# One ring of fourteen slots in place of a ring of four and a ring of ten, with its late loads issued by SyncE

### Which function is being tuned?

```python
h = relu(layernorm(x)); x = x + L0(h, adj)     # relu([h, adj @ h] @ W.T + b)
h = relu(layernorm(x)); x = x + L1(h, adj)     # below
h = relu(layernorm(x)); x = x + L2(h, adj)     # softmax attention masked by adj
h = relu(layernorm(x)); x = x + L3(h, adj)     # scaled products and a top 4 of distances

def L1(z, dist, W, B, mu, sigma):
    h = z @ W + B
    mask = (dist < 0.5) & ~eye(N, dtype=bool)
    r = where(mask, dist, 1.0)
    sens = exp(-(1.0 / r - 1.0 / mu[0]) ** 2 / (2.0 * sigma[0] ** 2))
    return where(mask, sens, 0.0) @ h
```

### Which lines change?

Raw and worked data share one ring of fourteen slots, and every step of a unit works in place. A load waits until the matmul of the unit fourteen earlier is done, instead of the Ln waiting for the unit ten (or eight) earlier; loads from the fifteenth unit on are issued by SyncE, between its stream loads, no longer by ScalarE. LEAD goes from 8 to 9, so in the second block (b == 1) VectorE does units 3 to 8 where it did 3 to 7. The places in ScalarE's list are set anew: RESULT_AT was 3, 8, 14, 20, 26, 32, 38, 44 and is 3, 8, 14, 21, 28, 34, 40, 46; ROWS_AT was 6, 12, 18, 24, 30, 36, 42, 48 and is 6, 12, 18, 25, 32, 38, 44, 50; TURNED_AT was 7, 14, 20, 26, 32, 38, 44, 50 and is 7, 14, 20, 27, 34, 40, 46, 52. The first use of the row slots and of f2_bc by the next stage waits for other units accordingly.

```diff
--- before.py
+++ after.py
@@ -40,10 +40,9 @@
 CW = CT * BW
 DADDS = 2 * NC
 STREAMS = 4
-RAWS = 4
-PARTS = 10
-LAST_PARTS = 8
-LEAD = 8
+SLOTS = 14
+AT_ONCE = 4
+LEAD = 9
 TURN_LAG = 5
 WIDE = 6
 AHEAD = 2
@@ -51,12 +50,11 @@
 UNITS = ([(c, i) for c in range(NC - 1) for i in range(WIDE)] + [(c, WIDE) for c in range(NC - 1)]
          + [(NC - 1, i) for i in range(WIDE + 1)] + [(c, WIDE + 1) for c in range(NC)])
 NU = len(UNITS)
-PART_OF = [k % PARTS if k < 5 * PARTS else (k - 5 * PARTS) % LAST_PARTS for k in range(NU)]
-BEFORE = [max((j for j in range(k) if PART_OF[j] == PART_OF[k]), default=None) for k in range(NU)]
-LAST_OF_PART0 = max(k for k in range(NU) if PART_OF[k] == 0)
-RESULT_AT = [3, 8] + [WIDE * b + PARTS - 8 for b in range(2, NB)]
-ROWS_AT = [6] + [WIDE * b + PARTS - 4 for b in range(1, NB)]
-TURNED_AT = [7] + [WIDE * b + PARTS - 2 for b in range(1, NB)]
+IN_RAW, IN_WORK, IN_F2 = 0, 4, 12
+LAST_OF_SLOT = [max(k for k in range(NU) if k % SLOTS == u) for u in range(SLOTS)]
+RESULT_AT = [3, 8, 14, 21, 28] + [WIDE * b + 4 for b in range(5, NB)]
+ROWS_AT = [6] + [k + 4 for k in RESULT_AT[1:]]
+TURNED_AT = [7] + [k + 6 for k in RESULT_AT[1:]]
 LAST_OF = [max(k for k in range(NU) if UNITS[k][1] == i) for i in range(NB)]
 BESIDE = {0: 0, 1: 1, 3: 2, 4: 3, 6: 4, 7: 5}
 TOP = 4
@@ -193,11 +191,12 @@
             return bank(i + 1) if i < WIDE else bank(i - WIDE)
 
         def part_of(k):
-            u = PART_OF[k]
-            return Q[:, CW * u:CW * (u + 1)] if u < 8 else f2_bc[:, CW * (u - 8):CW * (u - 7)]
-
-        def raw_of(k):
-            return A[:, STREAMS + k % RAWS, :]
+            u = k % SLOTS
+            if u < IN_WORK:
+                return A[:, STREAMS + u, :]
+            if u < IN_F2:
+                return Q[:, CW * (u - IN_WORK):CW * (u - IN_WORK + 1)]
+            return f2_bc[:, CW * (u - IN_F2):CW * (u - IN_F2 + 1)]
 
         def squared_on_vector(k):
             return k % 2 == 0 or k >= 40
@@ -225,7 +224,7 @@
         x_ld = [sem(f"x_ld{i}") for i in range(4)]
         inl_in = [sem(f"inl_in{u}") for u in range(4)]
         stream_in = [sem(f"stream_in{u}") for u in range(STREAMS)]
-        raw_in = [sem(f"raw_in{u}") for u in range(RAWS)]
+        raw_in = [sem(f"raw_in{u}") for u in range(AT_ONCE)]
         consts = sem("consts")
         early_in = sem("early_in")
         dconst = sem("dconst")
@@ -308,6 +307,14 @@
             def load_chunk(b, c):
                 sp.dma_start(A[:, c, :].rearrange("p (t i) -> p t i", t=CT),
                              adjT_v[:, CT * c:CT * (c + 1), bass.ds(b * BW, BW)]).then_inc(chunk_in[c], 16)
+
+            def load_raw(j):
+                c, i = UNITS[j + SLOTS]
+                k = j + SLOTS
+                sp.wait_ge(used[1], j + 1)
+                sp.wait_ge(s_mask, k - AT_ONCE + 1)
+                sp.dma_start(part_of(k).rearrange("p (t i) -> p t i", t=CT),
+                             adjT_v[:, CT * c:CT * (c + 1), i * BW:(i + 1) * BW]).then_inc(raw_in[k % AT_ONCE], 16)
 
             def stream_slot_free(n):
                 b, c = divmod(n, NC)
@@ -329,6 +336,9 @@
             for n in range(STREAMS, NB * NC):
                 stream_slot_free(n - STREAMS)
                 load_stream(n)
+                b, c = divmod(n - STREAMS, NC)
+                if b >= AHEAD and c in BESIDE:
+                    load_raw((b - AHEAD) * WIDE + BESIDE[c])
                 if n < NB:
                     sp.wait_ge(f1_mm, n - 3)
                     load_inl(n)
@@ -347,13 +357,17 @@
 
             for r in range(NT):
                 if r < 2:
-                    stream_slot_free(NB * NC - 4 + 2 * r)
-                    stream_slot_free(NB * NC - 3 + 2 * r)
+                    for n in (NB * NC - 4 + 2 * r, NB * NC - 3 + 2 * r):
+                        stream_slot_free(n)
+                        if n % NC in BESIDE:
+                            load_raw((NB - 1 - AHEAD) * WIDE + BESIDE[n % NC])
                 elif r < RS:
                     if r == 2:
-                        sp.wait_ge(used[1], 5 * PARTS)
+                        for j in range((NB - AHEAD) * WIDE, NU - SLOTS):
+                            load_raw(j)
+                        sp.wait_ge(used[1], max(LAST_OF_SLOT[IN_F2:]) + 1)
                         sp.dma_start(f2_bc[:, :], f2_row.partition_broadcast(P)).then_inc(f2_moved, 16)
-                    sp.wait_ge(r_log, NU - 2 * (RS - 1 - r))
+                    sp.wait_ge(used[1], max(LAST_OF_SLOT[2 * (r - 2):2 * (r - 1)]) + 1)
                 else:
                     sp.wait_ge(p_turned, 4 * (r - RS + 1))
                 load_row(r)
@@ -726,8 +740,13 @@
 
             def load_raw(k):
                 c, i = UNITS[k]
-                act.dma_start(raw_of(k).rearrange("p (t i) -> p t i", t=CT),
-                              adjT_v[:, CT * c:CT * (c + 1), i * BW:(i + 1) * BW]).then_inc(raw_in[k % RAWS], 16)
+                if k == IN_WORK + 4:
+                    act.wait_ge(f1_mm, NB)
+                    act.wait_ge(s_turned, NB)
+                if k == IN_F2:
+                    act.wait_ge(f2_moved, 16)
+                act.dma_start(part_of(k).rearrange("p (t i) -> p t i", t=CT),
+                              adjT_v[:, CT * c:CT * (c + 1), i * BW:(i + 1) * BW]).then_inc(raw_in[k % AT_ONCE], 16)
 
             act.wait_ge(consts, 3)
 
@@ -752,7 +771,7 @@
             for b in range(2, NB):
                 turned0(b - 2)
                 rows0(b)
-                if b - 2 < RAWS:
+                if b - 2 < AT_ONCE:
                     load_raw(b - 2)
             turned0(NB - 2)
             turned0(NB - 1)
@@ -786,18 +805,11 @@
 
             def inverse(k):
                 act.wait_ge(s_mask, k + 1)
-                if BEFORE[k] is not None:
-                    act.wait_ge(used[1], BEFORE[k] + 1)
-                elif k == 4:
-                    act.wait_ge(f1_mm, NB)
-                    act.wait_ge(s_turned, NB)
-                elif k == 8:
-                    act.wait_ge(f2_moved, 16)
-                nc.scalar.activation(part_of(k), raw_of(k), ACT.Ln, bias=tiny_c).then_inc(r_log, 1)
+                nc.scalar.activation(part_of(k), part_of(k), ACT.Ln, bias=tiny_c).then_inc(r_log, 1)
                 act.wait_ge(r_log, k + 1)
                 nc.scalar.activation(part_of(k), part_of(k), ACT.Exp, scale=-1.0).then_inc(r_inv, 1)
-                if k + RAWS < NU:
-                    load_raw(k + RAWS)
+                if k + AT_ONCE < SLOTS:
+                    load_raw(k + AT_ONCE)
                 if not squared_on_vector(k):
                     act.wait_ge(r_inv, k + 1)
                     nc.scalar.activation(part_of(k), part_of(k), ACT.Square, bias=nimu_c).then_inc(u_act, 1)
@@ -821,7 +833,7 @@
                 if r >= 2:
                     act.wait_ge(mx_ok, r - 1)
                 elif r == 1:
-                    act.wait_ge(used[1], LAST_OF_PART0 + 1)
+                    act.wait_ge(used[1], LAST_OF_SLOT[IN_WORK] + 1)
                 else:
                     act.wait_ge(g_ok[0], NB)
                     act.wait_ge(deg_mm, NB)
@@ -1105,8 +1117,8 @@
 
             def mask(k):
                 c, i = UNITS[k]
-                r = raw_of(k)
-                dve.wait_ge(raw_in[k % RAWS], 16 * (k // RAWS + 1))
+                r = part_of(k)
+                dve.wait_ge(raw_in[k % AT_ONCE], 16 * (k // AT_ONCE + 1))
                 if c == i:
                     for t in range(CT):
                         d = r[:, t * (BW + P):t * (BW + P) + P]
@@ -1150,7 +1162,7 @@
                     if c == 1:
                         add_rows(0, b - 1)
                         row_stats(0, b - 1)
-                    if b == 1 and c < 5:
+                    if b == 1 and c < LEAD - 3:
                         unit(3 + c)
                     if b >= AHEAD and c in BESIDE:
                         unit((b - AHEAD) * WIDE + BESIDE[c] + LEAD)
```

### What does the profiler show before the change?

How to read it: one execution, slowest core, us unless ns; L and a number is a source line. 1 busy time by engine, 2 the same in 40 slices (tenths; PEclk the granted TensorE clock), 3 DMA queues, 4 the chain that set the end, 5 groups by cost and what they waited for, 6 DMA issues and landing times.

```text
span 1783.1 us, 16465 instructions
## 1 busy us (share of the span) xinstructions
PE 1649.6 (93%) x5732; PEld 936.4 (53%) x5732; DVE 1312.1 (74%) x1255; ACT 1015.1 (57%) x819; POOL 319.6 (18%) x241
## 2 busy tenths in 40 slices
PE   6979999999897588898888999999999999999998
PEld 4634444444343477787777865444444444444443
DVE  4789877788879999999999913212399999953231
ACT  3588888887999988889878721000244544400000
POOL 1000000000215102120121212000001011067770
PEclk9989999999998799999999999999999999999999
DMA  9788887787563244354444549888500000099994
GB/s 328 266 291 307 278 286 271 276 286 281 194 206 137 94 149 169 146 210 171 172 163 150 178 169 315 281 282 278 189 0 0 12 0 12 31 329 362 364 357 135
DMA packets 158573, 362.11 MB, mean 203 GB/s; under 512 B 8481, under 2 KB 17569, under 8 KB 154289
## 3 DMA queue, kind: packets, MB, share of 16 engines
q1 hardware_dynamic: 112466, 276.86, 44.3%
q10 hardware_dynamic: 40176, 69.74, 11.7%
q0 software_dynamic: 5872, 14.75, 2.5%
HBM read 355.01 MB, written 6.31 MB: 203 GB/s over the span
## 4 chain that ended last, share of the span: by engine, by line
PE 57%; DVE 19%; issue 12%; ACT 9%; DMA 1%; SPq 0%; POOL 0%; DVEq 0%; ACTq 0%; POOLq 0%
PE ps L461 22%; PE ps L435 11%; PE ps L448 10%; DVE work L1256 6%; PE ps L669 4%; DVE adj_ring L1178 3%; DVE adj_ring L1175 3%; ACT adj_ring L850 3%; PE ps L566 3%; DVE work L1260 1%; ACT work L860 1%; PE ps L493 1%; ACT work L828 1%; DMA x_feat<-in_x 1%; ACT work_small L828 1%
## 5 line engine op out<-in xcount | busy, mean ns | idle before, releaser
L669 PE MATMUL ps<-work 128*128 128x512 f32 x512 | 261.8, 593 | 1.0 <-issue 0.7
L435 PE MATMUL ps<-adj_ring,table_a 128*128 128x512 f32 x512 | 230.7, 597 | 1.5 <-DMA adj_ring<-in_adjT 1.5
L574 PE MATMUL ps<-work,table_a 128*128 128x256 f32 x1024 | 226.3, 380 | 2.6 <-ACT table_a L766 2.6
L461 PE MATMUL ps<-adj_ring,table_a 128*128 128x512 f32 x512 | 221.3, 593 | 0.7 <-ACT table_a L946 0.7
L448 PE MATMUL ps<-work,table_b 128*128 128x512 f32 x432 | 199.0, 609 | 14.5 <-ACT work L808 14.5
L574 PEld LDWEIGHTS ps<-work,table_a 128*128 128x128 f32 x1024 | 192.6, 191 | 27.2 <-ACT table_a L766 2.9
L566 PE MATMUL ps<-ident,adj_ring 128*128 128x128 f32 x1024 | 138.3, 293 | 72.4 <-ACT work L860 42.5
L461 PE MATMUL ps<-adj_ring,table_b 128*128 128x512 f32 x448 | 195.8, 594 | 0.0
L566 PEld LDWEIGHTS ps<-ident,adj_ring 128*128 128x128 f32 x1024 | 123.0, 150 | 96.8 <-ACT work L860 50.7
L1349 POOL TENSOR_TENSOR small<-small,columns 128x4 f32<-128x4 f32 x16 | 57.9, 3620 | 619.0 <-DVE small L1072 619.0
L461 PEld LDWEIGHTS ps<-adj_ring,table_a 128*128 128x128 f32 x512 | 96.9, 190 | 119.8 <-issue 119.8
(11 more groups left out here) (171 smaller groups left out, 2202.7 us busy)
## 6 DMA issues: line engine op xcount, KB each, us to landing
adj_ring<-in_adjT SPq DMA_DIRECT2D x184, 1024.0 KB, 7.0
adj_ring<-in_adjT ACTq DMA_DIRECT2D x64, 1024.0 KB, 5.7
adj_ring<-in_adj SPq DMA_DIRECT2D x32, 2048.0 KB, 7.7
work<-in_adjT SPq DMA_DIRECT2D x8, 1024.0 KB, 10.2
work<-in_inlT SPq DMA_DIRECT2D x8, 512.0 KB, 13.8
x_feat<-in_x SPq DMA_DIRECT2D x4, 512.0 KB, 10.2
f_bc<-f_row SPq DMA_DIRECT2D x1, 2048.0 KB
table_plain<-h_stage POOLq DMA_DIRECT2D x8, 256.0 KB, 5.8
```

The lines of the kernel that those rows point to most:

```text
L435: mm = nc.tensor.matmul(bank(0), Ga[:, CT * c + k, :], A[:, n % STREAMS, k * BW:(k + 1) * BW], start=False, stop=c == NC - 1 and k == CT - 1)
L461: mm = nc.tensor.matmul(acc(b), G[:, CT * c + k, :], src(c, k), start=(c == 0 and k == 0), stop=(c == NC - 1 and k == CT - 1))
L574: mm = nc.tensor.matmul(acc2[:, h * 256:(h + 1) * 256], Ga[:, j, :], src[:, j - NT // 2 * part, :], start=j == 0, stop=j == NT - 1)
L669: nc.tensor.matmul(bank(b), z_st[u], zT[:, j * BW:(j + 1) * BW], start=True, stop=False)
```

### What were the times without the change?

| | |
|---|---|
| median of 3 runs (range) | 1785.62 us (1782.58 to 1788.87) |
| profiled execution, its span | 1784.75 us, 1783.1 us |
| granted TensorE clock, mean | 0.977 of full speed |
| TensorE busy, 150 to 450 us | 50.00 us in each 50 us |
| ScalarE from one last Exp of a unit to the next, in the tail | 5.82 us (471.13 to 476.95 us) |
| VectorE / ScalarE busy, 450 to 500 us | 42.65 / 49.72 us |

### What happened to the run time?

Slower: a run takes 1.8% more time than it did.

The changed kernel took 1813.77 us (median of 4 runs, 1812.81 to 1823.19) against 1784.23 us before (4 runs, 1782.58 to 1788.87): ratio 1.0179, 95% interval 1.0158 to 1.0200. It is slower by 29.5 us, or 1.8%, past the top of the forecast range.

What follows compares the result with a forecast made beforehand. TensorE, gapless from 150 to 450 us, passes earlier delays to the end; ScalarE paces the tail. Plus 7.5 (second block), 5.6 (tail) and 1 to 2 us (blocks 5 to 7) sum to plus 14: 1799 us, range 1787 to 1808.

Steps and rivals of the forecast that it cites:

- the price of the block ends from block 2 on: Later block ends: no cost named before block 5; at the ends of blocks 5 to 7 plus 1 to 2 us.
- the ring and the loads: Ring space and load issue: TensorE never waited for space and ScalarE's loads cost it no time, so removing them gains little.
- End of block 1: Second block: VectorE's added square of unit 8 waits for ScalarE's Exp behind the result's copy; TensorE resumes 7.5 us later.
- End of block 2: No term of its own: TensorE was taken as busy without a gap from 150 to 450 us.
- Ends of blocks 5 to 7: There the turned copy now also hangs on VectorE's unit of the last chunk: plus 1 to 2 us.
- The tail: After the last block, normalizing and turned copy stand two units later (11.6 us); about 5.6 us are not won back.
- The rival: Faster kernel: ScalarE's greater lead survives, its waits of 5.86 and 3.23 us go, about 1777 us; chance of faster 0.08.
- the sum of 14 us: Whole kernel: the added delays in the second block, at the ends of blocks 5 to 7 and after them, plus 14 us.

### Why the direction was right and the size half of what was measured

The main cause: VectorE's lead over TensorE (LEAD) was raised from 8 to 9 units. VectorE works one unit further ahead, and ScalarE's copies of layer 0's results stand at other units relative to it, so that at block ends and in the tail TensorE waits for VectorE and ScalarE while nothing is short of work, space or data. With LEAD and ScalarE's three lists of places set back, and the joint ring and SyncE's loads kept, the kernel took 1783.52 us, ratio to the kernel before 0.9998 (0.9987 to 1.0009), and not 1813.77. With LEAD 9 kept and only the lists set back it took 1826.26 us. Two separate repairs of the order, each on the changed kernel, gave back 11.2 us (unit 8 out of block 1 and the result of block 2 copied one unit later; its four runs, 1796.18 to 1809.78 us, leave this uncertain by several us) and 19.4 us (the turned copy of block 6 one unit earlier, the last normalizing and turned copy two), together 30.6, against the 29.5 lost. They were not run together, nor were the changed lists with LEAD 8.

The step of the forecast that failed is the price of the block ends from block 2 on (blocks are counted from 0). It gave the end of block 2 nothing and those of blocks 5 to 7 together 1 to 2 us; they cost 6.8 and 9.5 us.

**That the ring and the loads would change little: right.** The forecast counted no gain and no cost for them. The Trainium skill, "Trainium Kernel Development and Optimization", section Key Constraints, says that DMAs issued from different engines run on the same 16 DMA engines, so that issuing from several only saves issue time; the ratio of 0.9998 with the late loads moved from ScalarE to SyncE agrees.

**End of block 1, forecast plus 7.5 us: the size right, one link not always there.** The stretch of TensorE from its table to the next degrees went from 7.03 to 15.03 us, plus 8.0. In the three kernels without unit 8 in this block it was 7.03, 7.23 and 8.25 us, in the three with it 14.51, 14.83 and 15.03. The forecast said that VectorE's square of unit 8 stands behind TensorE's end of the block, through ScalarE's copy. In the changed kernel it doesn't: ScalarE was busy up to its copy at 123.76 us and did not wait for TensorE. VectorE's last wait was 1.82 us for ScalarE's Exp, and then the unit's mask (2.2) and square (2.3) themselves lay on the path, 6.3 us in all. Nor did ScalarE wait there with LEAD 9 and the lists of before; in the kernel with only the late copies moved it did, 1.28 us, and VectorE's wait was 3.23. So the copy's wait for TensorE adds 1.4 us where it happens, and most of the cost is VectorE's own work: TensorE already waited 5.98 us for VectorE there before the change, and VectorE got one unit more.

**End of block 2: missed, and it cost 6.8 us.** This is where the mechanism that the forecast had put at block 1 does hold. With LEAD 9 VectorE's unit in the last chunk became unit 14, ScalarE's copy of that block's result stands ahead of unit 14, and VectorE writes TensorE's next table only behind its unit. That is a circle: TensorE waits for VectorE's table, the table stands behind the square of unit 14, the square waits for ScalarE's Exp, and the Exp stands behind the copy that waited 10.66 us for TensorE. It costs TensorE a wait of 4.32 us. Behind it the matmuls ran slower: the stretch to the next table took 49.62 us and not 47.27, 2.35 more. The forecast took TensorE to be free of gaps from 150 us on, as it was before the change, but for 1 to 2 us at the ends of blocks 5 to 7; it didn't put LEAD 9 into block 2's last chunk. With LEAD 9 and the lists of before, the same 4.32 us stood at the end of six blocks, and the kernel took 1826.26 us.

**Ends of blocks 5 to 7, forecast plus 1 to 2 us together: the mechanism right at block 7 alone, the size wrong.** The forecast said that the turned copy, which TensorE needs for its table, now hangs on VectorE's square in the last chunk. Blocks 5 and 6 lost 1.1 us each, block 7 lost 7.3 us: a wait of 5.01 us for the copy and 2.1 us of slower matmuls. The rows of the kernel after, at the end of block 5 and then of block 7 (L1133 is the square, L820 the Exp ahead of the copy, L797 the copy):

```profile
344.39 2.35 DVE L1133 SCALAR_TENSOR_TENSOR work<-work,columns 128x2048 f32<-128x2048 f32 x1
...
347.14 2.08 ACT L820 ACTIVATE work<-work,columns 128x2048 f32<-128x2048 f32 x1
349.13 0.57 ACT L797 ACTIVATE y_turned<-ps 128x512 f32<-128x512 f32 x1
...
454.35 2.35 DVE L1133 SCALAR_TENSOR_TENSOR adj_ring<-adj_ring,columns 128x2048 f32<-128x2048 f32 x1
...
456.74 2.09 ACT L820 ACTIVATE adj_ring<-adj_ring,columns 128x2048 f32<-128x2048 f32 x1 [1.66 <-DVE adj_ring L1133]
```

At block 5 ScalarE did not wait for the square: it worked without a gap from 332.00 us to the copy, so ScalarE's own work on the units ahead of it held the copy back; block 6 is alike. At block 7 ScalarE waited 1.66 us for it. There VectorE does five squares in a row of work without a gap (from 416 us to 456.7), where in block 6 it did three and ScalarE the odd ones; its last square begins 47.4 us after the degrees that open the block, against 42.9 in block 6. The forecast gave the three ends one price, without going through block 7 by itself, and left the clock out.

**The tail, forecast plus 5.6 us: right, 6.6 measured.** The forecast said that the last normalizing and turned copy come two units later in ScalarE's list, and that ScalarE can't win all of that back because VectorE's squares lead by one unit more only. From the last degrees to the last table TensorE took 34.5 us before and 41.1 after. ScalarE's timeline in the kernel after shows the lead that it can't keep: VectorE's squares (L1133) hold back two of its last Exps (L820), by 5.35 and 2.09 us (the first is shown), ahead of the normalizing (L785). TensorE had waited for that since 484.4 us:

```profile
471.41 2.09 ACT L820 ACTIVATE adj_ring<-adj_ring,columns 128x2048 f32<-128x2048 f32 x1 [5.35 <-DVE adj_ring L1133]
...
493.08 1.64 ACT L785 ACTIVATE h_stage<-x_feat,small 128x128 f32<-128x128 f32 x4
```

Nothing behind it made the delay good: from the last table on both kernels take the same (506.89 to 550.78 us after, 479.56 to 523.27 before, to TensorE's first result of layer 1 in the tail). With the two copies two units earlier, and the turned copy of block 6 one, the stretch from the last degrees to that result was 73.05 us, against 85.02 in the changed kernel and 78.22 before, and the kernel took 1794.39 us.

**The rival, a faster kernel of about 1777 us through ScalarE's greater lead, did not come**, but the lead that it counted on is there: those 73.05 us are 5.2 less than before. With LEAD 9 and all lists as before the same stretch took 74.60 us, and with LEAD 8 in the joint ring 78.21. The changed kernel spends the lead by putting its copies two units later.

So the sum of 14 us lacks three things: the circle at block 2's end (4.5 of wait), the size at block 7's (5.2 of wait), and the clock behind both (2.35 and 2.1). They come to 14.1 us.

### What carries over to other kernels?

When one engine's lead over another is raised by one, write down for each hand-over what stands just ahead of it in the order of each engine, for every block, the first and the last ones by themselves: an engine's stretch without gaps in the trace of before says only that the old order had slack. A deeper ring gained nothing here, where no wait for a slot stood on TensorE's path, and the orders that came with it cost 29.5 us, because they tied one engine's copy to the end of the block of the engine that needs it. A wait of 4 to 5 us on TensorE should be priced with the slower matmuls behind it, here 1.8 to 2.35 us more.

### What did the runs show of the hardware?

The clock behind a short wait. In stretches of 10 us of TensorE (stretch, its length, busy us, number of matmuls, granted clock, DMA share, GB/s) of the kernel after, around its wait of 4.32 us at 195.9 us:

```profile
177.00:187.00 10.00, 10.00 (x24) 1.00 0.89 282
187.00:197.00 10.00, 5.68 (x23) 0.84 0.79 268
197.00:207.00 10.00, 10.00 (x23) 0.82 0.22 60
207.00:217.00 10.00, 10.00 (x28) 1.00 0.90 286
```

The clock is full, falls with the wait and is back to full in the last stretch; the mean of 0.82 is between its two levels, 1.2 and 2.4 GHz, of which the lower one held for part of the stretch. TensorE was idle 4.32 us before that and paid 2.35 us more in matmuls that ran slower. In the kernel with LEAD 9 and the lists of before the same wait stood six times; behind the five that another block follows it cost between 1.8 and 2.3 us more each (a block took 57.84 or 58.39 us, less the 51.59 of a block before the change and the 4.49 by which the stretch with the wait grew), so the price varies from one wait to the next of the same length. The waits of 0.86 us at the ends of blocks 5 and 6 of the changed kernel had next to no such cost (4.44 and 4.43 us from the table to the degrees, 4.32 before). The Trainium skill, "TensorE: Matmul & The Clock Gate", Part 1, describes a gate that passes only a part of the clock's pulses after TensorE has been idle; the rows above agree.
